# A two-layer perceiver block: first stage reordered, value weights folded into the film weights, kernel transforms behind the last mean

### What does this kernel compute?

```python
def _L0_xattn_ref(x_text, x_vision, ...):       # per batch: x_text 64x256, x_vision 1601x192
    Q = x_text @ Wq;  K = x_vision @ Wk         # 4 heads of 32
    scores = where(vision_mask, Q @ K.T / sqrt(32), -inf)
    topv, topi = top_k(scores, 32)
    attn = zeros.at[topi].set(softmax(topv))
    c_t = (attn.mean(axis=heads) @ (x_vision @ Wv)) * text_mask
    x = layernorm(x_text) * g_norm_in + b_norm_in
    scale_in, shift_in = split(c_t @ W_film_in + b_film_in)
    x = x * (1 + mod_gate * scale_in) + mod_gate * shift_in
    K = 2 * einsum('dn,dnl->dl', C * (exp(dtA) - 1) / A, exp(dtA * arange(L))).real
    y = irfft(rfft(x) * rfft(K)) + x * D_skip
    scale_out, shift_out = split(c_t @ W_film_out + b_film_out)
    xt = x_text + y * (1 + mod_gate * scale_out) + mod_gate * shift_out
    ...                                         # feed forward, then the other stages
```

### What does the change do?

- Context of batch 0 is loaded in two column parts (0 to 1,023 first); its first two score banks wait for the first part only. The mask rows are sent later, one by one.
- The rest of the start is rearranged: mask counts come first, part of the state computation moves from VectorE to GpSimd, the sines on ScalarE behind the first score copy.
- `row_scale` makes one 128x1 factor; ScalarE builds the diagonal. The sum of the top exponentials no longer waits for the last MATCH_REPLACE8.
- In the last unit the exponentials of the rest are left out: VectorE multiplies the marker comparison with the exponentials of all, in three column groups (5, 5 and 3 chunks of 128). Means and gathers go by the same groups, and those of the last unit are interleaved.
- `wv0` is multiplied into both film weights, scaled by the gate and kept; the film bias becomes row 65 of the second half, against a row of ones in `CX`. `context_values` and `film_rows` are gone.
- `kernel_dft` stands behind the last mean and gather. Ten short products (`warm_tail`) are added.
- Keys are stacked for each batch with a semaphore of its own; batch 1 behind the load of `wQ`. The small tiles of the third stage lie in another region, so it no longer waits for the stacking.

```diff
-        t = Arena(K_OR_T)
+        t = Arena(Z, z_free + 4 * J)
         latT, lat2 = t.take(P), t.take(2, 2, T)
...
+        GROUPS = (range(0, 5), range(5, 10), range(10, NJ))
+        GROUP_BANK = (4, 5, 4)
...
+            def warm_tail(n):
+                for _ in range(n):
+                    mm(PS[:, 7, 0:P], ones[:], ones[:], start=True, stop=True)
...
-                pe.wait_ge(S[f"ctxT{b}_in"], 32)
+                if r == 0:
+                    pe.wait_ge(S["ctxT0_first"], 32)
+                else:
+                    pe.wait_ge(S[f"ctxT{b}_in"], 32)
...
-            def mean(r):
+            def mean(r, g):
...
+                if r == UNITS - 1:
+                    pe.wait_ge(S["probs_last"], g + 1)
+                if hp and g == 2:
+                    pe.wait_ge(S["meanT"], len(GROUPS) * b + 1)
+                for c in GROUPS[g]:
...
-            def context_values(b):
-            def film_rows(f):
...
+            def film_weights_turn():
+                pe.wait_ge(S["wB_in"], 16 * 4)
+                pe.wait_ge(S["scores_sb"], 3)
+                for k in range(2):
+                    ks = slice(k * P, (k + 1) * P)
+                    pe.transpose(PS[:, 3, k * CD:k * CD + P], wB["wv0"][:, 0, ks], ident)
+                    i_ = pe.transpose(PS[:, 3, k * CD + P:(k + 1) * CD], wB["wv0"][0:CD1, 1, ks], ident[0:CD1, 0:CD1])
+                i_.then_inc(S["wv_psum"], 1)
+
+            def film_weights():
+                pe.wait_ge(S["wvT"], 1)
+                for f in range(2):
+                    for c, r in enumerate((P, CD1)):
+                        i_ = mm2(PS[0:r, 2 * f + c, :], [wvT[:, k, c * P:c * P + r] for k in range(2)],
+                                 [wB["film"][:, f, k, :] for k in range(2)])
+                i_.then_inc(S["wv_psum"], 1)
...
             for n in range(9):
                 pe_key(pe, mm, n)
             pe.wait_ge(S["kv_lo"], 7)
-            mean(0)
+            for g in range(len(GROUPS)):
+                mean(0, g)
+            film_weights_turn()
+            film_weights()
+            pe_key(pe, mm, 9)
             score(3)
-            pe_key(pe, mm, 9)
             pe_key(pe, mm, 10)
-            mean(1)
+            for g in range(len(GROUPS)):
+                mean(1, g)
             turn_powers(0)
             pe_key(pe, mm, 11)
             turn_powers(1)
             pe_key(pe, mm, 12)
             pe_key_low(pe, mm, 12)
-            gather(0)
+            for g in range(len(GROUPS)):
+                gather(0, g)
             gathered_turn(0)
+            pe.wait_ge(S["kv_lo"], 13)
+            warm_tail(6)
             turn_powers(2)
             turn_powers(3)
-            mean(2)
+            for g in range(len(GROUPS)):
+                mean(2, g)
             lag_products(0)
             lag_products(1)
-            context_values(0)
+            warm_tail(4)
+            mean(3, 0)
+            mean(3, 1)
+            gather(1, 0)
+            mean(3, 2)
+            gather(1, 1)
+            gather(1, 2)
             kernel_dft(pe, mm, 0)
+            gathered_turn(1)
             kernel_dft(pe, mm, 1)
-            for f in range(2):
-                film_rows(f)
-            mean(3)
-            gather(1)
-            gathered_turn(1)
-            context_values(1)
...
# VectorE
-                v.tensor_scalar(rowdiag[b][hp], twice_eye, rowst[:, q, 2:3], qmask[:, b:b + 1], ALU.mult, ALU.mult
-                                ).then_inc(S["rowdiag"], 1)
+                v.scalar_tensor_tensor(rowst[:, q, 3:4], rowst[:, q, 2:3], 1.0 / XH, qmask[:, b:b + 1], ALU.mult, ALU.mult
+                                       ).then_inc(S["rowscale"], 1)
...
-            v.tensor_tensor(rest[r % 2][:, 0:LAST_CUT], scores[r % 2][:, 0:LAST_CUT], rest[r % 2][:, 0:LAST_CUT], ALU.subtract
-                            ).then_inc(S["probs_last"], 1)
+            for g in GROUPS:
+                js = slice(g.start * P, min(g.stop * P, J))
+                v.scalar_tensor_tensor(rest[r % 2][:, js], rest[r % 2][:, js], 0.5 * LOW, scores[r % 2][:, js],
+                                       ALU.is_le, ALU.mult).then_inc(S["probs_last"], 1)
...
# TensorE, next stage
-                for k in range(2):
-                    i_ = mm(PS[:, FILM_BANK[f], :], ctT[:, k, :], wB["film"][:, f, k, :], start=False, stop=k == 1)
-                i_.then_inc(S["B_film_psum"], 1)
+                mm(PS[:, FILM_BANK[f], :], CX[:, 0, :], wB["film"][:, f, 0, :], start=True, stop=False)
+                mm(PS[:, FILM_BANK[f], :], CX[0:CD1 + 1, 1, :], wB["film"][0:CD1 + 1, f, 1, :], start=False, stop=True
+                   ).then_inc(S["B_film_psum"], 1)
...
# SyncE, loads
+            for name, js in (("ctxT0_first", slice(0, 1024)), ("ctxT0_in", slice(1024, J))):
+                load(ctxT[0][:, 0, js], ins["ctxT"][0, 0:P, js], name)
+                load(ctxT[0][0:CD1, 1, js], ins["ctxT"][0, P:CD, js], name)
...
             load(wQ_all, ins["wQ"], "wE_in")
+            sp.wait_ge(S["kv_lo"], len(KEY_STEPS))
+            stack(1)
```

More of the change, by code:

```diff
@@ L286, in perceiver @@
         textu8 = z.take(1).bitcast(U8)[:, 0:B]
+        wvT = z.take(2, CD)
+        film_bias = z.take(2, 512)
         z = Arena(Z, z_free)
@@ L395, in residual_out @@
             cp(X[:], PS[:, bk, 0:D]).then_inc(S["X_sb"], 1)
[L399 removed]
+        MADE = {name: n for n, name in enumerate(("ones", "cx_ones", "bias_ones", "ones16", "A_half", "minus16", "ident16"), 1)}
         XT = "ABCDEFG"
@@ L430, in both_halves, with c_done, c_made, head_done @@
             return mm(out_, lhs[1], rhs[1], start=False, stop=True)
+        C_PRODUCTS = ("lat", "qk", "v", "rot_q", "rot_k", "s", "pr_tp", "o", "oc_tp")
+        C_VECTORS = ("vz0", "rot", "qz0", "qz1", "sub", "oc")
+        HEAD_PRODUCTS = ("q", "valid", "qctx0", "qctx1")
+        HEAD_COPIES = ("qT", "valid", "qctx0", "qctx1")
+        def c_done(name):
+            return C_PRODUCTS.index(name) + 1
+        def c_made(name):
+            return C_VECTORS.index(name) + 1
+        def head_done(name):
+            return HEAD_PRODUCTS.index(name) + 1
+        def head_copied(name):
+            return HEAD_COPIES.index(name) + 1
         PIECES = [(0, 401), (401, 801), (801, 1201), (1201, J)]
-        STACKINGS = B * 3 * 4
+        STACKINGS = 3 * 4 + 2
         KEY_STEPS = [(b, m, i) for b in range(B) for m in range(2) for i in range(4)]
@@ L549, in pe_A @@
             mm2(PS[:, 7, 0:P], [first["wq0"][:, c, :] for c in range(2)], [xaT[:, c, :] for c in range(2)]
-                ).then_inc(S["q_psum"], 1)
+                ).then_inc(S["head_psum"], 1)
+            pe.wait_ge(S["valid_diag"], 1)
+            mm(PS[:, 4, 0:B], ones[32:32 + B, :], small[32:32 + B, 8:8 + B], start=True, stop=True
+               ).then_inc(S["head_psum"], 1)
             stay_warm(1)
             pe.wait_ge(S["first2_in"], 16)
-            pe.wait_ge(S["qT"], 1)
+            pe.wait_ge(S["head_sb"], head_copied("qT"))
             for c, w in enumerate((first["wk0t"][:, 0:P], wk0t_up)):
+                if c:
+                    pe.wait_ge(S["head_sb"], head_copied("valid"))
                 for h in range(XH):
@@ L574, in score @@
                 for n, (o, js) in enumerate(banks):
+                    if r == 0 and n == 2:
+                        pe.wait_ge(S["ctxT0_in"], 32)
                     mm(o, q0, ctxT[b][:, 0, js], start=True, stop=False)
                     if r == 0 and n == 0:
-                        pe.wait_ge(S["qctx"], 2)
+                        pe.wait_ge(S["head_sb"], head_copied("qctx1"))
                     if n == 0:
@@ L582, in score @@
                         i_.then_inc(S["scores_psum"], 1)
-            def mean(r):
+            def mean(r, g):
                 b, hp = r // 2, r % 2
[L588 to L596, removed]
-                    w = chunk(c)
[L598 to L611, removed]
+                if g == 0:
+                    pe.wait_ge(S["rowdiag"], r + 1)
+                    if r < UNITS - 1:
+                        pe.wait_ge(S["probs"], r + 1)
+                    if r == 2:
+                        pe.wait_ge(S["meanT"], len(GROUPS))
@@ new lines, in mean @@
+                if r == UNITS - 1:
[3 more added lines that the diff above has]
+                for c in GROUPS[g]:
+                    w = chunk(c)
+                    i_ = mm(PS[0:w, GROUP_BANK[g], mean_at(c):mean_at(c) + T], rest[hp][:, c * P:c * P + w], rowdiag[b][hp],
+                            start=hp == 0 and c in (0, 5), stop=hp == 1, skip_group_check=True)
+                i_.then_inc(S["mean_psum"], 1)
@@ L612, in gather @@
+            def gather(b, g):
+                if g == 0:
+                    pe.wait_ge(S["ctxN_in"], 32 * (b + 1))
+                    pe.wait_ge(S["kv_lo"], 12)
+                    if b:
+                        pe.wait_ge(S["cx_out"], 1)
+                pe.wait_ge(S["meanT"], len(GROUPS) * b + g + 1)
+                for c in GROUPS[g]:
```

(113 more changed lines are left out.)

208 lines of the change are left out of this document (100 added, 108 removed).

### What does the profiler show before the change?

The page is one execution under the profiler, slowest core; times in us unless marked ns, Lnnn a source line. Parts: engine busy times, 40 slices in busy tenths (PEclk is TensorE's granted clock), DMA queues, the critical chain, the costliest instruction groups (busy, mean ns, idle before and its releaser), DMA issues.

```text
span 309.4 us, 6389 instructions; the slowest of 8 cores (303.6 to 309.4 us)
## 1 busy us (share of the span) xinstructions
PE 273.6 (88%) x2691; PEld 199.5 (64%) x2691; DVE 179.1 (58%) x369; ACT 127.8 (41%) x248; POOL 75.9 (25%) x123
## 2 busy tenths in 40 slices
PE   8599999895999899998989989599999998957884
PEld 8344546464988655876878976356666766934773
DVE  4839999999982014043636437965888232177122
ACT  4145393675251124523432015135555832355330
POOL 3869669599261000010000040200000000000000
PEclk9869999998796679999999999758999999999998
DMA  7999000003805395899102049600000006000000
GB/s 186 246 344 303 19 0 0 3 0 82 266 0 182 120 207 99 172 215 427 48 7 96 2 165 360 146 2 2 5 3 4 4 2 239 36 0 0 2 0 17
DMA packets 11591, 31.04 MB, mean 100 GB/s; under 512 B 3653, under 2 KB 7753, under 8 KB 10539
## 3 DMA queue, kind: packets, MB, share of 16 engines
q1 hardware_dynamic: 11268, 30.37, 34.0%
q10 hardware_dynamic: 296, 0.28, 0.3%
HBM read 25.38 MB, written 0.13 MB: 82 GB/s over the span
## 4 chain that ended last, share of the span: by engine, by line
PE 54%; DVE 21%; POOL 8%; ACT 7%; issue 6%; DMA 3%; ACTq 0%; POOLq 0%; DVEq 0%
DVE z_region L896 5%; DVE z_region L893 5%; PE PS L1467 5%; PE PS L1494 4%; PE PS L1515 4%; DVE keys_region L1672 4%; PE PS L598 3%; PE PS L2006 3%; PE PS L2007 3%; DMA z_region<-z_region 3%; PE PS L503 2%; ACT z_region L344 2%; PE PS L504 2%; ACT keys_region L344 2%; PE PS L1065 2%
## 5 line engine op out<-in xcount | busy, mean ns | idle before, releaser
L410 POOL TENSOR_TENSOR bn<-bn,mhalf 128x1 f32<-128x1 f32 x10 | 5.5, 551 | 176.2 <-DVE bn L360 176.2
L1672 DVE TENSOR_REDUCE keys_region<-PS 128x1 f32<-128x401 f32 (+1 forms) x64 | 34.0, 570 | 10.3 <-PE PS L1467 9.5
L344 ACT ACTIVATE z_region<-PS 80x512 f32<-80x512 f32 (+9 forms) x42 | 23.8, 603 | 38.5 <-PE PS L598 6.7
L1623 ACT ACTIVATE keys_region<-PS 124x1024 f32<-124x1024 f32 (+1 forms) x28 | 26.5, 964 | 21.2 <-PE PS L1494 21.0
L893 DVE MAX8 z_region<-z_region 128x8 f32<-128x1601 f32 x16 | 29.2, 1826 | 4.6 <-ACT z_region L344 4.3
L344 ACT ACTIVATE keys_region<-PS 128x400 bf16<-128x400 f32 (+8 forms) x48 | 21.2, 482 | 19.9 <-PE PS L457 11.5
L896 DVE MATCH_REPLACE8 z_region<-z_region 128x1601 f32<-128x1601 f32 x16 | 29.0, 1810 | 0.0
L344 ACT ACTIVATE values_region<-PS 124x256 f32<-124x256 f32 (+2 forms) x28 | 11.9, 429 | 32.9 <-PE PS L504 27.9
L1467 PE MATMUL PS<-z_region,keys_region 97*64 97x400 bf16 (+1 forms) x128 | 21.8, 386 | 1.5 <-DVE keys_region L1672 0.7
L1494 PE MATMUL PS<-keys_region,z_region 100*64 100x128 bf16 (+2 forms) x416 | 18.5, 236 | 1.3 <-ACT keys_region L344 1.2
L359 DVE BATCH_NORM_STATS2 bn<-PS 128x6 f32<-128x256 f32 x6 | 2.6, 432 | 28.2 <-PE PS L1101 7.8
(11 more groups left out here) (360 smaller groups left out, 543.8 us busy)
## 6 DMA issues: line engine op xcount, KB each, us to landing
z_region<-keys_region SPq DMA_DIRECT2D x24, 200.1 KB, 5.4
w_region<-in_wD SPq DMA_DIRECT2D x1, 4008.0 KB, 15.3
w_region<-in_wF SPq DMA_DIRECT2D x1, 3072.0 KB, 12.2
z_region<-in_ctx SPq DMA_DIRECT2D x2, 1152.0 KB
w_region<-in_wB SPq DMA_DIRECT2D x1, 2048.0 KB, 9.4
values_region<-in_wG SPq DMA_DIRECT2D x1, 2048.0 KB, 8.6
w_region<-in_wB SPq DMA_DIRECT2D x1, 1792.0 KB
z_region<-in_ctxT SPq DMA_DIRECT2D x2, 800.5 KB, 9.6
```

The costliest lines, as they stand in the source:

```text
L344: return nc.scalar.activation(o, i, ACT.Copy, scale=scale)
L1623: nc.scalar.activation(eP[g % RING][0:r, 0:n, :], PS[0:r, 2 * (g % 2):2 * (g % 2) + n, :], ACT.Exp).then_inc(S["E_p"], 1)
L1672: v.tensor_reduce(emx[s % 2][:, n // len(PIECES), n % len(PIECES):n % len(PIECES) + 1], PS[:, piece_bank(s, n), 0:js[1] - js[0]], AXX, ALU ...
```

### What were the times without the change?

| what | before |
|---|---|
| median of the runs | 313.74 us (312.68 to 314.8) |
| the profiled execution's own time | 310.9 us |
| its span, slowest core | 309.4 us (cores: 303.6 to 309.4) |
| mean granted TensorE clock, that core | 0.930 |
| busy over the span | PE 88%, DVE 58%, ACT 41%, POOL 25% |
| busy in 30 to 80 us, of 50 us | DVE 49.0, PE 44.6, POOL 40.2, ACT 30.6 |
| granted clock 80:90, 90:100, 100:110 us | 0.91, 0.77, 0.67 |

### Did it help?

The kernel now needs 4.8% more time.

| what | before | after |
|---|---|---|
| median of the runs | 312.63 us (10 runs) | 327.28 us (11 runs) |
| ratio after to before | | 1.0476, 95% interval 1.0389 to 1.0563 |
| the profiled execution's own time, its span | 310.9, 309.4 us | 324.66, 322.8 us |
| spans of the eight cores | 303.6 to 309.4 us | 316.6 to 322.8 us |

A forecast was written before the change was run, and what follows sets the result against it. VectorE's four searches set the order until TensorE becomes the limit from the fourth search on; 313.7 less 4 (film products earlier) less 1 (later key stacking) gives about 308.5 us, range 301 to 314.

The forecast's parts named there:

- fold: TensorE multiplies value weights into film weights between mean 0 and score 3: sixteen 512-column passes, about 7.5 us with turns.
- waits and the clock: TensorE to the film products: work grows about 4.5 us, about 6 of waits filled (50 to 115 us), slow clock returns about 1.
- The prediction's other side: Late mean 1, later searches and transforms waiting for TensorE at low clock, stacking colliding with weight loads: near 321 us.
- The step on mean 1: TensorE ahead of the fourth search: mean 1 7.5 us later, ending near 71; search starts near 70.5, not 66.
- TensorE as the limit from there on: From the fourth search's start, TensorE is the limit; film products end near 110.5 us, a gain of about 4.
- First scores 1.5 us earlier: At the start, 1,024 context columns land before the rest, bringing the first scores forward about 1.5 us.
- The searches themselves: VectorE sheds small setup (1.1 us) and the 128x64 row scale (1.30 us, three times): about 4 us more.
- The tail: TensorE from the last mean to the film products: its slow clock gives back about 1 us.
- The context values: Sixteen 64-column passes leave TensorE's queue, 3.4 us, priced by the last mean's 5.58 us for 26 passes.
- Later stacking: Stacking keys later takes a wait from the stage following the film products: about 1 us.

### Why was the prediction wrong?

It said 308.5 us, with 301 to 314, from film products that end at 110.5 us on the profiled core, where they had ended at 114.6; the kernel took 327.28, and they ended at 123.0 on its profiled core. By the median of the eight cores they moved from 111.3 to 122.3.

**The main cause.** TensorE stops twice, ahead of mean 0 and ahead of the last mean, and its clock halves behind both stops. Both stops come from the order of ScalarE's queue: the two sines behind the first score copy, and the last sum of top exponentials behind the two lag copies. With the sines moved ahead the film products ended 7.4 us earlier, with the last sum moved ahead 7.3, with both 14.5 (107.8 against 122.3; before: 111.3). The loss at that point is 11.0 us. The rest of the change, fold included, is thus 3.5 us ahead of the kernel before by this mark, and 3.4 by the load of `wF`. Leaving the fold out gives back much as well (9.5 us), but that work was in the forecast; the stops were not. That the whole kernel is faster with both is not shown; its times spread from 308.68 to 341.28 us.

**The step that failed: waits and the clock.** The prediction counted that TensorE's queue would grow by 4.5 us and would fill about 6 us of old waits, and that the low clock would give back about 1. It looked at the queue that does the work and not at the queue that feeds it. From 48 us to the end of the film products TensorE stood still for 6.6 us before, and for 8.5 after on the profiled cores: old waits were filled, but new ones came, 2.56 and 3.43 us, and the clock went down with them. On the profiled core the granted clock was 1.00 at 50 to 51 us, with TensorE hardly busy, and 0.50 from 52 us on, while it was busy nearly all the time. The stretches at 1.00 and 0.50 are the two levels, 2.4 and 1.2 GHz. By the Trainium skill, "TensorE: Matmul & The Clock Gate", Part 1, the default state is the throttled one and activity releases it; the trace agrees in that the clock was low behind the pause, with mean 0 at 5.45 us and 2.90 where there was none. With the first pause filled by products of ones and all else left alone, the film products ended 4.7 us earlier. With the sines moved ahead, filling the last pause as well made them end another 4.0 earlier.

The prediction's other side, near 321 us, named a late mean 1 and the low clock. Both came, but it named no pause as their cause, and its time too was short of the measured one.

**The step on mean 1 was right in kind, and too small.** It said that the fold delays mean 1 to about 71 us, so that the fourth search starts near 70.5. Mean 1 ended at 80.4 on the profiled core and the search started at 80.52. Mean 1 began 16.5 us later (77.51 and not 61.04) where 7.5 was forecast. The fold was priced at 7.5 us; with turns and about half of it at the low clock it took 11.1 (56.5 to 67.65). At the full clock, with the sines moved ahead, it took 9.1, so the price was also 1.6 too low. That the film products with and without the fold then differ by just 7.5 us (114.9 and 107.4) is luck: without it the pause ahead of the last mean grows from 3.4 to 4.4. The other 5.3 us were mean 0, which began 2.8 us later and took 2.5 longer. With the sines moved ahead, the search started at 72.4.

**TensorE as the limit from there on was right, with the fold in place.** From the end of mean 1 to the pause ahead of the last mean it stood still for 1.0 us of 20, and with only the last sum moved ahead it went into the last mean without a wait, 1.4 us after VectorE's first product for it was ready. Moving the fold behind mean 1 made search 3 start 8.7 us earlier and the end 3.2 later; this proves little, as the fold's copies then held up the search for 13.6 us in its middle. But ScalarE's order decided how well TensorE was fed, and this was in no term of the sum.

**"First scores 1.5 us earlier" was wrong.** Search 0 started at 23.0 us, where it had started at 22.2. The first product did start earlier (11.12 and not 12.04), but its second half needs the mask row, whose DMA now goes out at 7.67 us (5.46 before); TensorE waited 2.54 us for it, to 14.75, where it began at 13.93 before. The data that lands last sets the start.

**The searches themselves** did get shorter: from the start of search 0 to that of search 1 it is 15.1 us and not 16.3, and all four take 61.8 us without their waits, and not 65.0. The forecast of about 4 counted the old row scale as 1.30 us three times; the rows are 1.30, 1.17 and 0.85. The gain was lost in waits, 2.52 and 8.23 us ahead of searches 2 and 3 and 2.25 within the last.

**The tail.** From the start of the last mean to the end of the film products it took 17.2 us before and 18.1 after, with a low clock on the way in all cores of both; with both pauses gone 14.7, at the full clock. The context values that left this stretch were priced at 3.4 us by a mean at the low clock; in the trace they took 2.9. **Later stacking** was to bring 1 us; from the load of `wD` to that of `wF` it was 45.2 us in both.

### What carries over to other kernels?

When work moves from one engine to another, follow what it waits for in the queue that feeds it: an instruction that is ready at 17.8 us and stands behind a wait of 9 us sets a chain back by 6. Price a new pause of TensorE by the work behind it as well as by its length (here 3.4 us of pause cost 7), and to tell waiting from clock, fill the pause with products that serve nothing and change nothing else: what comes back is clock.

### What did the hardware show that was not expected?

On the profiled core TensorE was busy from 23 to 48.3 us but for 0.4 us, at the full clock, stood for 2.56 us, and from 52 to 61 us was granted 0.50, though it was busy nearly all of that time. All eight cores were at 0.50 from 53 to 61 us, with TensorE busy for 7.4 of these 8.

In the kernel before, the clock also fell without a pause. On core 0 TensorE was busy all the time from 90 to 100 us, through one-row products (the constant rows) and the last mean, and the granted clock was 1.00 up to 96 us and 0.50 from 97 (columns: width of the stretch, busy time of PE, PEld, DVE, ACT, POOL, then the granted clock, DMA share, GB/s):

```profile
95.00:96.00 1.00, 1.00 (x12) 1.00 (x10) 0.00 (x0) 0.28 (x1) 0.00 (x0) 1.00 0.92 393
96.00:97.00 1.00, 1.00 (x10) 0.88 (x8) 0.00 (x0) 0.32 (x1) 0.00 (x0) 0.60 0.99 426
97.00:98.00 1.00, 1.00 (x9) 0.75 (x10) 0.00 (x0) 0.49 (x2) 0.00 (x0) 0.50 1.09 426
```

With the sines and the last sum moved ahead, mean and gather ran at 1.00 on all eight cores, behind other work. Why the clock fell here was not tried.

The row factor of 128x1 on VectorE took 1.85 us where it ran beside two GpSimd products of 128x1024 (4.07 us together), and ended as they did, at 103.2 us. It took 0.16 us at 60.89, where nothing ran beside it. By the Trainium skill, "SBUF — State Buffer", "SBUF: two separate sides", VectorE and GpSimd share a port pair; a VectorE instruction with two SBUF inputs and a GpSimd instruction that reads SBUF both need it, the first to start holds it to its end, and the other waits. These numbers agree with it.
